# One list of steps for all engines, or a table of steps for each, in a fused convolution, attention and routing kernel

## The edit

Each engine gets a table of its own: a dictionary from a piece of work to the steps at which this engine does it, counted from the image's own zero, 80 steps (`STEPS`) after that of the image before. Preparations have negative steps, the second norm ends at step 184, the logits leave at 241. An engine goes through its turns and steps, and at each step through all images, oldest first (`images_at`). The same table serves the start and the end: there is no list of its own for them any more. The steps were found by a search over orders. `STEPS` sets only how the images interlock.

With it go: `bank_free` and `last_user`, which work out from TensorE's table which piece of work used a bank last, and wait for what empties it; a wait of the exponential for the transposes that read the same half of `prob`; bank 0 for all images in the preparation (image 1 had bank 4); two `norm_tmp` buffers in place of one, and a norm on Pool in two parts, `centre` and `finish`; the offsets of image b+2 in place of b+1 on TensorE in turn b.

The diff, cut to its core:

```diff
@@ -37,6 +37,69 @@
 PW = BR * W
 PIECES = T // PW
 REACH = 5
+STEPS, ROUND = 80, 242
+PE_AT = dict(
+    turn=[-140],
+    groups=[-133],
+    offsets=[-117],
+    mix=[-50, -47, -40, -30, 3, 7, 10, 15],
+    pair=[-33, -32, -27, -25, 1, 5, 6, 9, 13, 14, 18, 22, 23, 25, 28, 29],
+    back=[35],
+    norm=[52],
+    project=[84],
+    score=[88, 91, 96, 106, 112, 116, 121, 125],
+    prob=[92, 97, 111, 114, 117, 119, 122, 124, 126, 129, 131, 134],
+    value=[99, 118, 136, 160],
+    out=[162],
+    norm2=[181],
+    gate=[184])
+ACT_AT = dict(
+    raw=[-147],
+    leave=[-127],
+    tent=[-116, -114],
+    columns=[-63, -58, -50, -45, -37, 0, 5, 9],
+    rows=[-60, -55, -51, -38, 1, 3, 6, 10],
+    half=[15, 19],
+    norm=[40],
+    query=[82],
+    exp=[84, 88, 92, 98, 103, 107, 112, 117],
+    prob=[87, 91, 101, 104, 106, 108, 111, 114, 116, 118, 119, 121],
+    out=[125],
+    norm2=[174],
+    logits=[176])
+DVE_AT = dict(
+    raw=[-141],
+    statistics=[-140],
+    scales=[-137],
+    distances=[-117],
+    weights=[-56, -55, -52, -48, -46, -44, -42, -41, -40, -39, -38, -36, -35, -34, 1, 6, 8, 9, 12, 13, 14, 16,
+        17, 18],
+    sum=[21, 27],
+    tokens=[29],
+    mean=[31],
+    variance=[35],
+    key=[85],
+    max=[87, 91, 95, 102, 106, 110, 113, 117],
+    total=[160],
+    weigh=[162],
+    attend=[163],
+    mean2=[164],
+    variance2=[170])
+POOL_AT = dict(
+    normalise=[-160],
+    centre=[1],
+    norm=[2],
+    centre2=[83],
+    norm2=[84])
+SP_AT = dict(
+    second=[-154],
+    tents=[-78],
+    load=[-77, -76, -75, -73, -72, -71, -70, 0],
+    logits=[241])
+DVE_CHOICE = [31, 35, 36, 37, 38]
+ACT_CHOICE = 32
...
@@ -160,10 +223,6 @@
         self.s = {n: sem("p_" + n) for n in ("pad0 x_t raw_lo raw_hi st mv grp gcp vv rs1 rstd nmr pn off_mm off_sb t_raw t_abs "
                                              "t_ok mx m1 m2 m3 m4").split()}
-    def bank(self, b):
-        return 4 if b == 1 else 0
     def rows(self, b):
         return self.img[0:C, b % 2, HALO:HALO + H, :]
...
     ident, mask = cst("ident"), cst("mask")
-    NU = 36
...
-        AT_PAIR = [9 * i // 4 for i in range(2 * PIECES)]
-        AT_Z = [AT_PAIR[2 * g] + 1 for g in range(PIECES)]
-        AT_TENTS = [AT_PAIR[2 * g] + 2 for g in range(PIECES)]
-        AT_HALF = AT_PAIR[9] + 1
-        AT_X, AT_RAW, AT_STATS, AT_GROUPS, AT_SCALES = 25, 26, 28, 30, 31
-        AT_OFF, AT_LEAVE, AT_DISTANCES, AT_TENT = 7, 8, 9, 10
-        AT_BACK = 1
-        AT_SUM, AT_SQUARES, AT_LN, AT_QKV = 3, 6, 8, 11
-        AT_SCORES = [14, 16, 18, 26, 29, 32, 35, 39]
-        AT_PROBS = AT_SCORES[1:] + [AT_SCORES[-1] + 3]
-        AT_VALUES = [AT_PROBS[t + 1] + 3 + t // 4 for t in range(0, NT, 2)]
-        AT_OUT = AT_VALUES[-1] + 1
-        AT_SUM2, AT_SQUARES2 = AT_OUT + 3, AT_OUT + 5
-        AT_LN2, LOGITS_AFTER = NU + AT_SCORES[2] + 3, 2
-        STEPS = AT_LN2 + LOGITS_AFTER + 3
-        AFTER_LOGITS, LAST_AFTER_LOGITS = 3, 6
-        AT_LN2_LATE = NU + AT_SCORES[4] + 2
-        AT_CHOICE = [3, 5, 7, 9, 16]
-        def at_ln2(a):
-            return AT_LN2_LATE if isinstance(a, int) and a == B - 2 else AT_LN2
-        assert AT_PROBS[-1] + 2 - NU < AT_QKV and AT_OUT - NU < AT_SCORES[0] and STEPS - NU <= AT_SCORES[3]
+        in_z = ("turn", "groups", "offsets", "mix")
+        in_s = ("norm", "project", "score", "norm2", "gate")
+        in_p = ("prob", "out")
+        def last_user(names, a, n, beside, lone=None):
+            found = None
+            for name in names:
+                for i, at in enumerate(PE_AT[name]):
+                    if beside:
+                        image = min((a * STEPS + n - at - 1) // STEPS, B - 1)
+                        if image == B - 1 and name in ("score", "prob") and i % 2 != (0 if lone is None else lone):
+                            image -= 1
+                        if image >= 0 and (found is None or image * STEPS + at > found[0]):
+                            found = (image * STEPS + at, name, image, i)
+                    else:
+                        before = at - (0 if at < n else ROUND)
+                        if found is None or before > found[0]:
+                            found = (before, name, a if at < n else a - 1, i)
+            return found[1:] if found else None
+        def bank_free(pe, names, a, n, beside, lone=None):
+            user = last_user(names, a, n, beside, lone)
+            if user is None:
+                return
+            name, b, i = user
+            if name == "turn":
+                pe.wait_ge(prep.s["raw_lo"], b + 1)
+                pe.wait_ge(prep.s["raw_hi"], b + 1)
...
+            if name == "score":
+                pe.wait_ge(s["ex"], ONE + b * NT + i + 1)
...
+            if name == "prob":
+                pe.wait_ge(s["pe"], ONE + b * NCK + i + 1)
+            if name == "out":
+                pe.wait_ge(s["at"], ONE + 2 * (b + 1))
...
+        def pool_prepare(pool, b, n):
+            if n in POOL_AT["normalise"]:
+                prep.normalise(pool, b)
...
+            if n in POOL_AT["centre"]:
+                norm.centre(pool, tok[:, image(a)], a, s["ln"])
+            if n in POOL_AT["norm"]:
+                norm.finish(pool, normed(a), a, s["ln"], s["pv"], below(ONE + (a - 1) * (NT // 2)))
...
+        def act_prepare(act, b, n):
+            if n in ACT_AT["raw"]:
+                prep.keep_raw(act, b, 0)
+            if n in ACT_AT["leave"]:
+                prep.leave(act, b)
+            if n in ACT_AT["tent"]:
+                prep.tent(act, b, ACT_AT["tent"].index(n))
+        def act_convolve(act, b, n):
+            if n in ACT_AT["columns"]:
+                q = PIECES * b + ACT_AT["columns"].index(n)
+                column_tents(act, q, 0)
+                column_tents(act, q, 1)
+            if n in ACT_AT["rows"]:
+                keep_rows(act, PIECES * b + ACT_AT["rows"].index(n))
+            if n in ACT_AT["half"]:
+                conv_leave(act, b, ACT_AT["half"].index(n))
...
+        def dve_prepare(dve, b, n):
+            if n in DVE_AT["raw"]:
+                prep.keep_raw(dve, b, 1)
+            if n in DVE_AT["statistics"]:
+                prep.statistics(dve, b)
+            if n in DVE_AT["scales"]:
+                prep.scales(dve, b)
+                if b == 0:
+                    dve.wait_ge(s_rest, 16 * (1 + len(soon)))
+                    for h in range(2):
+                        dve.tensor_copy(exact[C:P, h, 0, :], ident[C * h:C * h + C, :]).then_inc(s_exact, 1)
+                        dve.tensor_copy(exact[C:P, h, 1, :], mask[C * h:C * h + C, :]).then_inc(s_exact, 1)
+            if n in DVE_AT["distances"]:
+                prep.distances(dve, b)
+                if b == B - 1:
+                    prep.largest_of_all(dve)
+        def dve_convolve(dve, b, n):
+            if n in DVE_AT["weights"]:
+                g, ky = divmod(DVE_AT["weights"].index(n), K)
+                weights(dve, PIECES * b + g, ky)
+            if n in DVE_AT["sum"]:
+                conv_sum(dve, b, DVE_AT["sum"].index(n))
+            if n in DVE_AT["tokens"]:
+                dve.wait_ge(f["xo"], b + 1)
+                add_halves(dve, b, s["x1"])
+                if b == B - 1:
+                    prep.largest_shift(dve)
         def dve_attention(dve, a, n):
-            if n == AT_SUM:
+            if n in DVE_AT["mean"]:
...
+        def pe_prepare(pe, b, n):
+            if n in PE_AT["turn"]:
+                bank_free(pe, in_z, b, n, True)
+                prep.to_channels(pe, b)
+            if n in PE_AT["groups"]:
+                bank_free(pe, in_z, b, n, True)
+                prep.group_sums(pe, b)
+            if n in PE_AT["offsets"]:
+                bank_free(pe, in_z, b, n, True)
+                if b == 0:
+                    pe.wait_ge(s_rest, 16 * (1 + len(soon)))
+                    pe.wait_ge(s_late, 16 * len(late))
+                prep.offsets(pe, b)
+        def pe_convolve(pe, b, n, touched):
+            if n in PE_AT["mix"]:
+                bank_free(pe, in_z, b, n, True)
+                mix_rows(pe, PIECES * b + PE_AT["mix"].index(n))
+            if n in PE_AT["pair"]:
+                i = PE_AT["pair"].index(n)
+                conv_pair(pe, b, i, touched)
+                if b == B - 1 and i == 2 * PIECES - 1:
+                    pe.wait_ge(f["z_sb"], NG4)
+                    prep.largest_in_row(pe)
+            if n in PE_AT["back"]:
+                conv_back(pe, b)
         def pe_attention(pe, a, n, beside=True):
...
+            if n in PE_AT["score"]:
+                t = PE_AT["score"].index(n)
+                if not (alone(a) and t == 1):
+                    bank_free(pe, ("score",) if alone(a) and t % 2 else in_s, a, n, beside, t % 2 if alone(a) else None)
+                pe_score(pe, a, t)
+            if n in PE_AT["prob"]:
+                i = PE_AT["prob"].index(n)
+                if not (alone(a) and i == 1):
```

(80 more changed lines are left out.)

296 lines of the change are left out of this document (92 added, 204 removed).

## The program it belongs to

```python
x = x + deform_conv(group_norm(x))     # 3x3 taps, offsets from a second 3x3 convolution, bilinear samples
t = to_tokens(x)                       # 8 x 1024 x 64
t = t + causal_attention(ln(t))        # one head of 64, q, k, v with biases
t = t + routed_ffn(ln(t))              # 32 experts, each takes its 8 tokens with the largest probability
```

## Where the time went without the edit

| what | value |
|---|---|
| median of 3 runs | 603.13 us (601.17 to 604.64) |
| the profiled execution | 603.12 us, span of its instructions 601.3 us |
| TensorE busy | 467.2 us, 78% of the span |
| VectorE, ScalarE, Pool busy | 329.6, 297.3, 151.9 us |
| DMA | 75.82 MB, mean 126 GB/s |
| mean granted clock of TensorE | 0.84 |

### One profiled run, no edit

One profiled execution on the slowest core, in us unless ns is written; L12 is line 12 of the kernel. 1 busy time (PEld: TensorE's weight loads), 2 busy tenths in 40 slices (PEclk: granted clock), 3 DMA queues, 4 the chain that ended last, 5 costly groups with the idle time before them and its releaser, 6 DMA issues. The chain is left out here.

```text
span 601.3 us, 13944 instructions
## 1 busy us (share of the span) xinstructions
PE 467.2 (78%) x5841; PEld 334.7 (56%) x5841; DVE 329.6 (55%) x478; ACT 297.3 (49%) x544; POOL 151.9 (25%) x121
## 2 busy tenths in 40 slices
PE   2408767999889979997999799879889766824494
PEld 1205545666667656775676576557666544614263
DVE  3224668577657666866684687657763642213024
ACT  1223533776737665755767476757544533511110
POOL 4300035025033412343052325030521132031000
PEclk9856967999959998997899699979887985855579
DMA  9489697578357736855595468356610000006506
GB/s 224 88 184 218 155 224 178 148 189 193 89 120 168 173 98 145 185 129 131 134 207 137 109 161 194 88 129 168 147 43 10 1 1 1 10 2 140 182 2 140
DMA packets 33646, 75.82 MB, mean 126 GB/s; under 512 B 22313, under 2 KB 25258, under 8 KB 27242
## 3 DMA queue, kind: packets, MB, share of 16 engines
q1 hardware_dynamic: 28698, 72.90, 52.0%
q10 hardware_dynamic: 4880, 1.98, 1.3%
HBM read 64.70 MB, written 7.01 MB: 119 GB/s over the span
## 5 line engine op out<-in xcount | busy, mean ns | idle before, releaser
L743 DVE TENSOR_TENSOR wring<-stage 96x640 f32<-96x640 f32 x192 | 163.8, 878 | 100.7 <-ACT stage L582 92.3
L923 PE MATMUL psum<-wring,zring 96*64 96x160 f32 (+4 forms) x1728 | 154.1, 317 | 20.9 <-DVE wring L743 20.9
L923 PEld LDWEIGHTS psum<-wring,zring 96*64 96x64 f32 x1728 | 121.1, 155 | 50.7 <-issue 48.6
L615 ACT ACTIVATE pT<-psum 128x512 f32<-128x512 f32 (+2 forms) x96 | 46.8, 487 | 71.2 <-PE psum L810 70.6
L793 PE MATMUL psum<-kT,qT 64*128 64x128 f32 (+4 forms) x400 | 56.6, 388 | 28.3 <-DVE kT L701 13.3
L589 ACT ACTIVATE zring<-psum 96x768 f32<-96x768 f32 x64 | 51.5, 805 | 48.9 <-PE psum L890 48.7
L890 PE MATMUL psum<-kern,img 64*32 64x192 f32 x1536 | 64.4, 370 | 8.0 <-ACT zring L589 4.1
L705 DVE TENSOR_REDUCE negmax<-psum 128x1 f32<-128x128 f32 (+3 forms) x64 | 48.2, 755 | 34.5 <-PE psum L798 33.4
L810 PE MATMUL psum<-const,prob 128*128 128x128 f32 x288 | 55.9, 306 | 9.0 <-ACT pT L615 5.8
L643 ACT ACTIVATE prob<-psum,negmax 128x128 f32<-128x128 f32 (+3 forms) x64 | 47.1, 736 | 28.5 <-DVE negmax L705 28.0
L793 PEld LDWEIGHTS psum<-kT,qT 64*128 64x128 f32 x400 | 36.8, 212 | 43.3 <-issue 28.1
(11 more groups left out here) (115 smaller groups left out, 534.3 us busy)
## 6 DMA issues: line engine op xcount, KB each, us to landing
stage<-near SPq DMA_DIRECT2D x192, 288.0 KB, 4.9
w<-in_w SPq DMA_DIRECT2D x1, 2080.0 KB
tok<-in_x SPq DMA_DIRECT2D x8, 256.0 KB, 5.3
img<-img SPq DMA_DIRECT2D x8, 256.0 KB, 3.5
images<-img SPq DMA_DIRECT2D x8, 256.0 KB, 3.7
w<-in_w SPq DMA_DIRECT2D x1, 2048.0 KB
near<-tents SPq DMA_DIRECT2D x32, 45.0 KB
shifts<-offT SPq DMA_DIRECT2D x8, 128.0 KB, 5.1
```

What stands on the lines that cost most here:

```text
L615: act.activation(pT[:, t % DEEP, j * P:(j + nb) * P], psum[:, prob_bank(n, a), 0:nb * P], ACT.Copy).then_inc(s["pe"], 1)
L743: dve.tensor_tensor(rows[:, ky, :, place], stage[0:KX, q % STG, ky, 1:, :], stage[0:KX, q % STG, ky, 0, :].unsqueeze(1).to_broadcast([KX, ...
L923: ins = pe.matmul(psum[C * e:C * e + C, 2 + half, (lo % 16) * W:(lo % 16 + n) * W], zring[0:KX, q % ZRING, i % 2 * 2 + e, ky * C:(ky + 1) ...
```

## Expected

TensorE bounds the middle, where one late kT copy and the half clock cost 7.7 us per image. Start -10.5, middle -40.0, last convolution -10.3, tail +2.0 make -58.8: 603.1 to 544 us, range 528 to 576.

## On the chip

New time over old: 0.9002, so faster.

The kernel after takes 543.38 us (median of 4 runs, 540.63 to 543.43), the kernel before, on the same chip, 602.83 us: ratio 0.9002, 95% interval 0.8964 to 0.9041. The forecast was 544. The profiled execution has a span of 541.6 us against 601.3: -59.7 us. The sum was right, its terms were not: the two largest missed by 8.5 and 11.6 us, in opposite directions.

What follows compares the result with a forecast made beforehand.

Steps and rivals of the forecast that it cites:

- the middle: Score 0 of image 0 to score 0 of image 6: 331.0 us falls to 291.0, period 49.3 us: -40.0 us.
- the last convolution: Score 0 of image 6 to the last pair: 26.8 us falls to 16.5 with waits: -10.3 us.
- the start: Up to score 0 of image 0: it comes at 102.5 us against 113.03: -10.5 us, least certain term, 0 to -14.
- the tail: After the last pair: +5.6 us to project, -3.6 from there to output of image 7; sum +2.0, between -3 and +8.
- These waits make 1.3 us; for what I can't place I add 0.7: In each turn of the middle: TensorE's remaining placed waits 1.3 us, plus an allowance of 0.7 us.
- `offsets`: Middle, per turn: offsets two images ahead wait up to 0.7 us for the copy into the second half of img.
- better than walked: Rival: start and middle need none of the allowances, 2 us a turn: 531 us; chance 0.12.
- the tents of image 1 are ready at 61: Start: these tents come at 61 us, not 65.5, and win back the 6 us lost before the first pair.
- projection to output: Tail, image 7: 33 us against 36.5, as the choice's last part no longer precedes its second max: -3.6 us.
- The clock did not stay low: Rival, middle: one wait of two us per image stays and brings the half clock back: 576 us; chance 0.14.
- VectorE did not become the limit: Rival, middle: Pool's passes slow VectorE's weights, so pairs wait 2.7 us more per turn: 560 us; chance 0.19.
- A second half so late that the kernel is slower than before: Rival: the second half of image b+2 comes 8.5 us late for offsets, with the half clock: 626 us; chance 0.04.

Runs made afterwards that it cites:

- experiment 2: Changed kernel with the kT copy behind all three weight products of piece 5: 590.27 us, ratio 0.9787; behind the first only: 562.58 us, ratio 0.9279.
- experiment 4: Kernel before, shared list kept, VectorE alone reordered round kT: ratio 0.9686; with the sums of the second norm moved ahead too: 580.45 us, ratio 0.9612.
- experiment 1: Kernel before with one number changed, VectorE copying kT one step earlier: 614.36 us, ratio 1.015.
- Experiment 6: Changed kernel with filler matmuls in the start: 543.45 us; fillers and late choice: 537.72 us; no fillers, pieces 3 to 15 loading only their first third: 533.56 us.
- second tail version: Changed kernel with the late choice, and the sums of the second norm of image 6 behind kT of image 7: 539.64 us, ratio 0.8961.
- both versions with fillers: Changed kernel with matmuls nobody reads where TensorE waits in the start: 543.45 us, ratio 0.9002; the same with the late choice: 537.72 us, ratio 0.8923.
- late choice: Changed kernel with the choice of the first group moved behind the last maximum of image 7: 539.05 us, ratio 0.8911.
- experiment 5: Changed kernel with the late choice: 539.05 us; image 6's second norm sums also later: 539.64 us; late choice with load 3 before the second half: 564.22 us.
- experiment 3: Changed kernel with load 3 put before the copy of the second half of img on SyncE, images 2 to 7: 566.89 us, ratio 0.9338.

## Review

### Why the prediction came out right, and which of its terms did not

The forecast was right to 1 us by luck: the middle and the last convolution gave 13.6 us more than forecast, the start, the tail and the rest 12.6 us less.

*The mechanism of the middle* held. A late result on VectorE held TensorE for about 2 us, the clock halved behind it, and the whole came back in each turn. Undone in the new table it costs 19 to 47 us (experiment 2), mended in the old list it gives 23 (experiment 4). I had not seen that the old list can't mend it with one step (experiment 1).

*The size of the middle* was off: -51.6, not -40.0. The period is 46.8 us (`conv_sb` at 129.0 and, five turns later, at 363.1), not 49.3. My three terms in it add up, for the six turns, to 279 us of work and 12 of waits; measured are 274.2 busy and 5.2 idle. So of the 11.6 us between forecast and result, 6.8 are waits and 4.8 are work. "These waits make 1.3 us; for what I can't place I add 0.7" was the larger mis-sized term: idle time is 0.9 us a turn in all. Of the placed ones `back` was right (0.2 each) and `offsets` was not: 0.2 us once, not up to 0.7 each. The work of a turn came out 0.9 us shorter than 46.2 + 2 x 0.57. The instructions are the same and no shorter one by one (a matmul of a mix 329 ns, of the largest pairs 306 ns in both traces); what shortens their sum, no run shows. The rival "better than walked" (531) gives the middle 279 us, as measured, but by waits of nothing, so half by chance.

*The last convolution* was missed the same way: 14.5 us against "15.1 us at full clock, 16.5 with waits". Less than 15.1, so the work was counted too high there as well.

*The start* failed the other way: -2.0, not -10.5. Up to the first pair the walk holds within 0.7 us; the last pair of image 0 ends at 79.3 (walked 77), the offsets of image 2 start at 87.3 (84), pair 0 of image 1 at 91.3 (88.5), and score 0 lies 19.7 us behind that, not 14. The step that failed is the walk from "the tents of image 1 are ready at 61" on: it has no term for a piece that lands late, though the earlier trace rows showed the DMA engines at 0.88 there, and none for a half clock behind the wait, the very cost that it had priced in the middle. Pair 4 of image 1 waits 3.69 us for its weights, and the 10.1 us behind it run at half clock (the projection takes 3.78 us). Experiment 6 gives both their sizes: with lighter loads 8.3 us come back, 3.5 ahead of that pair and 4.8 in the clock behind it. The second share needs no lighter loads: with full loads and a shorter wait the same stretch took 6.3 us in the second tail version and in both versions with fillers. Score 0 of image 0 came at 104.3 and 105.9 us in the two traces with fillers, at 107.3, 110.0 and 111.0 in those without (second tail version, late choice, after).

*The tail*: +5, not +2.0. Last pair to projection was 24.4 us (walked 24.3); the reason given, the choice ahead of max 7, accounts for 1.3 us of it (experiment 5). The step that failed is projection to output: 35.8 us, not 33, where before took 36.5. That taking the choice's last part away would give 3.6 us was wrong; it gave 0.7. TensorE's idle time there fell from 9.1 to 7.8 us and its busy time rose from 27.4 to 28.1. `kT` of image 7 has three instructions of image 6 ahead of it (0.7 us, experiment 5), and its scores wait 2.97 us where before they waited 2.19; what makes the rest, no run separates.

*The rivals.* The clock did not stay low; but experiment 3 shows how near it was, for one DMA later in SyncE's queue gives 567, within 9 us of the rival's 576, by its very mechanism. VectorE did not become the limit at 81% busy. A second half so late that the kernel is slower than before was not reached: waits of 2.5 us in a turn gave 20 to 24 us. The Trainium skill (TensorE: Matmul & The Clock Gate, Part 1: The HAM clock gate) says that the clock follows how busy TensorE has been of late; the traces agree: the clock fell behind 1.50 us of wait (experiment 2), and behind two waits of 0.93 and 0.80 us (experiment 4).

The lowest median of a version that computes the whole result is that of the table with the late choice and fillers, 537.72 us, ratio 0.8923; it is not told apart from the late choice alone (0.8911).

### What to carry to other kernels

When one engine is busy for nearly the whole period, price a late result as its wait plus the half clock behind it: here 9.0 us of waits cost 22.9, and 23.0 cost 43.5. Before moving one instruction earlier, list what then stands between it and the next thing somebody waits for; if that is too much, the block must be moved as a whole (experiment 1 moved the copy and lost 11 us, experiment 4 its block and won 23). A walk needs its allowances where transfers are dense: at a DMA share of 0.93 this one was 8.5 us short, at 0.74 it was 11.6 us too long.

### What the hardware showed that was not expected

From one run to the next of the same order in the start, the wait before one pair was 3.69 or 1.38 us; behind the longer one TensorE ran at half clock for 10 us, behind the shorter one not at all, and the first score came 11.1 or 6.3 us after that pair. The granted clock that a trace records is not always what the durations say: from 30 to 53 us it is 0.51 in after and 1.00 in the second tail version, and yet a mix takes 1.52 us there in both (0.87 at full clock), so durations should be read beside it. And TensorE can be busy for 46.42 of 46.80 us with VectorE, ScalarE and Pool at 81, 76 and 41% beside it, without a wait over 0.25 us.
